# Weights of the last tiles copied by ScalarE from resident w1, exponentials of three routings as powers on GpSimd

**Profiler page.** The page is one execution under the profiler, slowest core; times in us unless marked ns, Lnnn a source line. Parts: engine busy times, 40 slices in busy tenths (PEclk is TensorE's granted clock), DMA queues, the critical chain, the costliest instruction groups (busy, mean ns, idle before and its releaser), DMA issues.

```text
span 545.3 us, 9877 instructions
## 1 busy us (share of the span) xinstructions
PE 487.2 (89%) x3280; PEld 301.5 (55%) x3280; DVE 414.4 (76%) x1419; ACT 347.3 (64%) x304; POOL 169.2 (31%) x119
## 2 busy tenths in 40 slices
PE   8898888668999899999989999999999999999930
PEld 6442223104454454546646546789987787788920
DVE  4999999899886899896988976584566676665400
ACT  1899999999999999999997998331111110111100
POOL 2000008150049361068271333054321221322332
PEclk9699999789999989999989999999999999999975
DMA  4104930046323157115184344837699669755322
GB/s 138 40 0 166 426 113 1 1 161 232 127 78 88 29 162 232 68 61 174 21 237 117 127 147 117 318 83 258 175 343 350 209 240 322 240 148 165 63 28 29
DMA packets 33081, 82.29 MB, mean 151 GB/s; under 512 B 4583, under 2 KB 25191, under 8 KB 26247
## 3 DMA queue, kind: packets, MB, share of 16 engines
q1 hardware_dynamic: 25200, 72.05, 37.0%
q0 software_dynamic: 7232, 9.59, 9.9%
q10 hardware_dynamic: 599, 0.02, 0.1%
HBM read 65.49 MB, written 16.16 MB: 150 GB/s over the span
## 4 chain that ended last, share of the span: by engine, by line
ACT 32%; DMA 28%; PE 22%; issue 6%; DVE 6%; POOL 5%; POOLq 0%; SPq 0%; DVEq 0%; ACTq 0%
ACT hbuf L773 26%; DMA out<-y_sb,meta 24%; PE rho L882 9%; PE h_ps L924 6%; PE y_bank L936 5%; ACT hbuf L779 5%; DMA out<-y_sb,late_id 4%; POOL hbuf L674 2%; POOL row_scratch L689 1%; PE misc L862 1%; POOL out L699 1%; DMA hgT<-in_x 1%; ACT hgT L805 1%; DVE rows L1178 1%; DVE hbuf L1115 1%
## 5 line engine op out<-in xcount | busy, mean ns | idle before, releaser
L773 ACT ACTIVATE hbuf<-hbuf 128x2048 f32<-128x2048 f32 (+3 forms) x160 | 248.5, 1610 | 16.6 <-DVE hbuf L1115 16.6
L1115 DVE TENSOR_SCALAR hbuf<-featT,txtb 128x512 f32<-128x512 f32 x514 | 221.7, 497 | 0.4
L882 PE MATMUL rho<-hbuf,wpad 128*32 128x512 f32 x1232 | 166.3, 627 | 24.1 <-ACT hbuf L779 12.5
L699 POOL DMA_INDIRECT out<-y_sb,meta x37 | 84.8, 2293 | 221.6 <-DVE y_sb L1340 131.9
L924 PEld LDWEIGHTS h_ps<-xsT,w_st 128*128 128x128 f32 x960 | 112.4, 194 | 29.4 <-issue 22.6
L924 PE MATMUL h_ps<-xsT,w_st 128*128 128x128 f32 x960 | 119.1, 281 | 4.9 <-DVE xsT L1309 2.4
L936 PE MATMUL y_bank<-w_sb,hgT 128*128 x512 | 120.7, 385 | 1.0 <-DVE y_sb L1340 0.8
L936 PEld LDWEIGHTS y_bank<-w_sb,hgT 128*128 128x128 f32 x512 | 93.9, 191 | 31.4 <-issue 20.7
L805 ACT ACTIVATE hgT<-h_ps 128x1024 f32<-128x1024 f32 x33 | 33.6, 1017 | 111.9 <-PE h_ps L924 111.8
L882 PEld LDWEIGHTS rho<-hbuf,wpad 128*32 128x32 f32 x1232 | 31.1, 111 | 110.7 <-ACT hbuf L773 40.8
L1315 DVE STREAM_TRANSPOSE xsT<-xs 32x64 f32<-32x64 f32 x272 | 64.1, 236 | 3.5
(11 more groups left out here) (174 smaller groups left out, 297.3 us busy)
## 6 DMA issues: line engine op xcount, KB each, us to landing
w_st<-in_w SPq DMA_DIRECT2D x30, 1024.0 KB, 5.1
hbuf<-in_w SPq DMA_DIRECT2D x15, 1024.0 KB, 8.5
w_sb<-in_w SPq DMA_DIRECT2D x8, 1024.0 KB, 13.3
row_scratch<-pad SPq DMA_DIRECT2D x33, 132.5 KB, 2.5
xs<-row_scratch SPq DMA_DIRECT2D x33, 132.5 KB, 4.9
x_res<-in_x SPq DMA_DIRECT2D x4, 512.0 KB, 5.9
out<-x_res SPq DMA_DIRECT2D x4, 512.0 KB, 5.0
hgT<-in_x SPq DMA_DIRECT2D x3, 512.0 KB, 4.0
```

What stands on the lines that cost most here:

```text
L699: g.indirect_dma_start(out=out, out_offset=bass.IndirectOffsetOnAxis(ap=meta[at, i % METAS, 0:1].bitcast(I32), axis=0), in_=y_sb[at, i % Y ...
L773: ins = s.activation(h, h, ACT.Tanh)
L882: ins = t.matmul(rho[q % 2][32 * j:32 * j + 32, :], wpad[:, c, 31 - r:63 - r], hbuf[:, k % HB, j, :], start=(k == 0), stop=(last and c == ...
L1115: ins = v.tensor_scalar(hbuf[:, k % HB, j:j + 1, :], featT[:, c, q:q + 1, :], txtb[:, c, bb, CG * r + j:CG * r + j + 1], None, ALU.add)
```

**Timings so far.**

| | before |
|---|---|
| time, median of 3 | 543.59 us |
| the profiled execution: time / span | 547.07 / 545.3 us |
| TensorE matmul busy | 487.2 us (89%) |
| VectorE busy | 414.4 us (76%) |
| ScalarE busy | 347.3 us (64%) |
| GpSimd busy | 169.2 us (31%) |
| TensorE from 400 to 500 us | busy throughout, clock 1.00 |
| DMA share, 400 to 420 / 500 to 520 us | 1.00 / 0.35 |
| chain that ended last | ScalarE 32%, DMA 28%, TensorE 22% |

**Computes.**

```python
def xattn(features, text, q_masks, Ws, W, w, b, Wcw, bcw, Wcb, bcb):   # 2 x 1024 rows, 77 texts, D = 256
    h = tanh((text @ Ws)[:, None, :, :] + (features @ W)[:, :, None, :] + b)
    att = softmax(h @ w + (1 - q_masks) * -1e30, axis=-1)              # over the 77 texts
    txt_h = att @ text
    return tanh(txt_h @ Wcw.T + bcw) * features + tanh(txt_h @ Wcb.T + bcb)

def ffn(x, router_w, w1, w2):                                         # 8 experts, 2 per token, H = 1024
    vals, idx = top_k(softmax(x @ router_w.T), 2)
    for e in range(8):
        out += sum(where(idx == e, vals, 0)) * (gelu(x @ w1[e].T) @ w2[e].T)
    return out

x = x + tanh(g_xattn) * xattn(layernorm(x), ...)
x = x + tanh(g_ffn) * ffn(layernorm(x), ...)
```

**Modification.** w1 of all eight experts is loaded once into hbuf as its buffers come free at the end of the attention. For the tail ScalarE copies each needed w1, and for a mixed tile also its second w2, from SBUF into one of three slots; the third slot is half of featT. Tiles 16 to 18 load their w1 into these slots by DMA. For the first three of the four routings the exponential over the scores (128x320) and that of the router (128x32) are taken by GpSimd as powers of e in its list of work; the fourth stays on ScalarE.

```diff
+JOBS = [(i, n) for i in range(SURE, NT) for n in range(PIECES + 1 if mixed(i) else 1)]
+def staged_in(i, n):
+    return (JOBS.index((i, n)) + 2) % 3
 def home(i):
-    return 2 + i - SURE + SPARE if SURE - SPARE <= i < SURE else i % 2
+    return i % 2 if i < 16 else (2, 0, 1)[i - 16]
...
+        euler = sb("euler", [P, TPQ * TP])
...
+            def keep_weights(*experts):
+                for e in experts:
+                    sp.wait_ge(h_used, NBLK * NQ - HB + e + 1)
+                    sp.dma_start(w1_all[:, e], w1[:, e]).then_inc(w1_all_in, 16)
...
+            keep_weights(0, 1, 2)
+            weights_of(15)
+            rows_of(17)
+            weights_of(16)
+            keep_weights(3, 4)
             rows_of(18)
+            weights_of(17)
+            keep_weights(5, 6)
+            weights_of(18)
+            keep_weights(7)
...
             def root(q):
+                if q < NQ - 1:
+                    pool.wait_ge(shifted_ok, q + 1)
+                    g.tensor_tensor(sc[:].rearrange("p n c -> p (n c)"), euler[:], sc[:].rearrange("p n c -> p (n c)"),
+                                    ALU.pow).then_inc(exp_ok, 1)
                 pool.wait_ge(var2_ok, q + 1)
...
             def scatter(q):
+                if q < NQ - 1:
+                    pool.wait_ge(pick_ok, q + 1)
+                    g.tensor_tensor(dl[:].rearrange("p n e -> p (n e)"), euler[:, 0:TPQ * E],
+                                    dl[:].rearrange("p n e -> p (n e)"), ALU.pow).then_inc(rexp_ok, 1)
...
             def settle(step, q):
+                if step in ("exp", "exp_router") and q < NQ - 1:
+                    return
...
+            def stage(job):
+                i, n = JOBS[job]
+                at = entry(i) + min(n, PIECES - 1)
+                act.wait_ge(table_ok, NQ)
+                e = act.value_load(tab_e[0:1, at:at + 1], min_val=0, max_val=E - 1)
+                user, part = freed_by(job)
+                if part < PIECES:
+                    act.wait_ge(h_ps_ok, user + 1)
+                else:
+                    act.wait_ge(y_ps_ok, user + 1)
+                if n < PIECES:
+                    act.wait_ge(w1_all_in, 16 * E)
+                    s.activation(weights_at(i, n), w1_all[:, bass.ds(e, 1)].rearrange("p o c m -> p (o c) m"),
+                                 ACT.Copy).then_inc(staged_ok, 1)
+                else:
+                    s.activation(weights_at(i, n), w2_sb[:, bass.ds(e, 1)].rearrange("p o c d -> p (o c) d"),
+                                 ACT.Copy).then_inc(staged_ok, 1)
...
             for i in range(SURE, NT):
                 gelu(i, i % 2)
+                stage_behind(i)
```

More of the change, by code:

```diff
@@ L78 @@
 NTAB = SURE + SPOTS
-SPARE = 3
 METAS = 8
@@ L99, in adds_to @@
     return 16 * (1 + sum(PIECES if mixed(j) else 1 for j in range(i + 1)))
-def kept_in(s, n):
-    return (SPARE + 3 * s + n) % HB
+JOBS = [(i, n) for i in range(SURE, NT) for n in range(PIECES + 1 if mixed(i) else 1)]
+def staged_in(i, n):
+    return (JOBS.index((i, n)) + 2) % 3
 def home(i):
-    return 2 + i - SURE + SPARE if SURE - SPARE <= i < SURE else i % 2
+    return i % 2 if i < 16 else (2, 0, 1)[i - 16]
 def same_home(i):
-    return [j for j in range(i) if not mixed(j) and home(j) == home(i)]
+    return [j for j in range(i) if home(j) == home(i)]
 def landed(i):
@@ L276, in flamingo_moe @@
         w1_all = hbuf[:].rearrange("p b (c u) m -> p b c (u m)", c=DC)
-        w2_all = hbuf[:].rearrange("p b j (h d) -> p b (j h) d", d=D)
+        w_slots = (w1_st[:, 0], w1_st[:, 1], featT[:, 1].rearrange("p (c u) m -> p c (u m)", c=DC))
         h_rows = featT[:, 0, 0:H // QT, :].rearrange("p a b -> p (a b)")
@@ L344, in flamingo_moe @@
         xs_in = [sem("xs_in" + str(n)) for n in range(4)]
-        w1_in = [sem("w1_in" + str(n)) for n in range(2 + SPARE)]
-        mixed_in = [sem("mixed_in" + str(n)) for n in range(MIXED)]
+        w1_in = [sem("w1_in" + str(n)) for n in range(3)]
+        w1_all_in = sem("w1_all_in")
+        staged_ok = sem("staged_ok")
         turned_ps_ok = sem("turned_ps_ok")
@@ L462, in y_at, with weights_at @@
             return misc[0][:, 0:D] if i == NT - 1 else y_ps
-        def w1_at(i):
-            return w1_st[:, i % 2] if home(i) < 2 else w1_all[:, home(i) - 2]
+        def weights_at(i, n):
+            place = w_slots[home(i) if i < SURE else staged_in(i, n)]
+            return place if n < PIECES else place.rearrange("p c (h d) -> p (c h) d", d=D)
         @block.sync
@@ L520, in weights_of @@
                     if home(i) >= 2:
-                        sp.wait_ge(h_used, NBLK * NQ - HB + home(i) - 1)
+                        sp.wait_ge(h_used, NBLK * NQ)
                     elif same_home(i):
                         sp.wait_ge(hg_ok, same_home(i)[-1] + 1)
-                    sp.dma_start(w1_at(i), w1[:, bass.ds(e, 1)].rearrange("p o c m -> p (o c) m")).then_inc(
+                    sp.dma_start(weights_at(i, 0), w1[:, bass.ds(e, 1)].rearrange("p o c m -> p (o c) m")).then_inc(
                         w1_in[home(i)], 16)
[L527 to L548, removed]
+            def keep_weights(*experts):
+                for e in experts:
+                    sp.wait_ge(h_used, NBLK * NQ - HB + e + 1)
+                    sp.dma_start(w1_all[:, e], w1[:, e]).then_inc(w1_all_in, 16)
             res_load(0)
@@ L589, in _ @@
             weights_of(14)
-            rows_of(16, 17)
-            weights_of(15, 16, 17, 18)
+            rows_of(16)
+            keep_weights(0, 1, 2)
[3 more added lines that the diff above has]
+            keep_weights(3, 4)
             rows_of(18)
+            weights_of(17)
+            keep_weights(5, 6)
+            weights_of(18)
+            keep_weights(7)
             pads(3)
             sp.wait_ge(table_ok, 3 + 1)
-            weights_of(19, 20)
             settled(3)
@@ L598, in _ @@
             x1_store(3)
[L599 to L626, removed]
+            rows_of(22, 23, 24, 25, 26, 27, 28, 29, 30, 31, 32, 33, 34, 35, 36)
         @block.gpsimd
@@ L631, in _ @@
             g.memset(negh[:], -0.5).then_inc(pool_const, 1)
+            g.memset(euler[:], 2.718281828459045)
             g.memset(ident[:], 0.0).then_inc(pool_const, 1)
@@ L811, in _, with freed_by, stage_behind @@
                         gelu(i, i % 2)
+            def freed_by(job):
+                if job < 3:
+                    return SURE - 3 + job, 0
+                return JOBS[job - 3]
+            def stage(job):
[15 more added lines that the diff above has]
+                                 ACT.Copy).then_inc(staged_ok, 1)
+            staged = []
+            def stage_behind(i):
+                while len(staged) < len(JOBS):
+                    user, part = freed_by(len(staged))
+                    if user > (i if part < PIECES else i - 1):
+                        return
+                    stage(len(staged))
+                    staged.append(i)
             for g in range(LAST, END):
@@ L816, in _ @@
                     gelu(i, i % 2)
+                    if i >= SURE - 2:
+                        stage_behind(i)
             for i in range(SURE, NT):
                 gelu(i, i % 2)
+                stage_behind(i)
         @block.tensor
@@ L917, in up @@
                     pe.wait_ge(xsT_ok, i + 1)
-                    pe.wait_ge(w1_in[home(i)], 16 * (len(same_home(i)) + 1))
+                    if i < SURE:
+                        pe.wait_ge(w1_in[home(i)], 16 * (len(same_home(i)) + 1))
+                    else:
+                        pe.wait_ge(staged_ok, JOBS.index((i, 0)) + 1)
                     if i:
@@ L923, in up @@
                         at = slice(k * P, (k + 1) * P)
-                        ins = t.matmul(h_ps[:, at], w1_at(i)[:, c, at], xsT[:, i % 2, c, :],
+                        ins = t.matmul(h_ps[:, at], weights_at(i, 0)[:, c, at], xsT[:, i % 2, c, :],
                                        start=(c == 0), stop=(c == DC - 1))
@@ L943, in up_mixed @@
                 pe.wait_ge(xsT_ok, i + 1)
-                pe.wait_ge(mixed_in[MIX.index(i)], 16 * (PIECES + 1))
+                pe.wait_ge(staged_ok, JOBS.index((i, PIECES - 1)) + 1)
                 pe.wait_ge(hg_ok, i)
@@ L950, in up_mixed @@
                             ins = t.matmul(h_ps[at, m * QT:(m + 1) * QT], xsT[:, i % 2, c, at],
-                                           w1_all[:, kept_in(MIX.index(i), n), c, m * QT:(m + 1) * QT],
+                                           weights_at(i, n)[:, c, m * QT:(m + 1) * QT],
                                            start=(c == 0), stop=(c == DC - 1), skip_group_check=True)
@@ L963, in down_mixed @@
                 expert(i)
+                pe.wait_ge(staged_ok, JOBS.index((i, PIECES)) + 1)
                 pe.wait_ge(turned_ok, 2 * (MIX.index(i) + 1))
@@ L969, in down_mixed @@
                     ins = t.matmul(y_ps[PIECE:P, :], hgT[:, i % 2, c, PIECE:P],
```

(2 more changed lines are left out.)

**Forecast.** The prediction took the serial chain of output additions, slowed by weight loads, to set the end, not TensorE. From 543.6 us it took 14 off for the tail and added 2 for the attention: 532 us, range 521 to 547.

**After the run.** New time over old: 1.292, so slower.

| | before | after |
|---|---|---|
| time, median of 4 runs | 543.85 us (543.12 to 545.93) | 703.18 us (702.40 to 704.37) |
| ratio, 95% interval | | 1.292 [1.288, 1.297] |
| span of the profiled execution | 545.3 us | 702.2 us |
| matmul / VectorE / ScalarE busy | 487.2 / 414.4 / 347.3 us | 491.6 / 414.3 / 388.1 us |
| GpSimd busy | 169.2 us | 344.3 us |

A forecast was written before the change was run, and what follows sets the result against it.

The forecast's parts named there:

- an estimate of 6 us: Attention, GpSimd: one power over 320 elements takes 6 us, assuming most of the 1.04 us for 4 elements is fixed.
- The rival that it named: Attention: power costs 50 ns per element, 16 us each; three routings lose 7 us each, about 552 us; slower: 0.21.
- the router's powers need no term of their own: Attention, GpSimd: the forecast priced only the 320-element power and gave the router's exponentials no cost.
- 5 us of sums in hand: Attention, third routing: VectorE gets exponentials some 8 us late, ScalarE has about 5 us in hand; attention 2 us longer in sum.
- the power queues behind GpSimd's earlier work: Attention, third routing: the power also waits behind an addition issued at 261.22, making VectorE's exponentials some 8 us late.
- ScalarE gains about 5 us per routing: Attention, three routings: each drops a 1.28 us table load, 0.47 exponential, 2.23 waiting and a load back.
- the chain of additions ends the kernel before: Tail: serial additions, not TensorE, set the end; without weight loads, 4.5 us each, the end comes some 14 us earlier.
- the copies fit on ScalarE and the eight loads land in time: Tail: copies of about 1.9 us beside a 1.0 Gelu fit under TensorE's 7.2 us per tile; loads land before tile 19.

**Why the prediction was wrong.**

The main cause of the measured time is the price of a power on GpSimd. The exponential over the scores of one routing, 128x320, took ScalarE 0.47 us and takes GpSimd 52 us; VectorE waits for it in a fixed order of work, ScalarE waits for VectorE and TensorE for ScalarE, so that three times 52 us are added nearly whole. VectorE's waits for these three were 160.4 us and for the three router exponentials 11.5 us, 171.9 together; the attention became 169.7 us longer. With the exponentials back on ScalarE and all else as in the change the kernel took 532.33 us; with the powers put alone into the kernel before it took 715.43. Powers of GpSimd for which nobody waited, 104 us in all, did not lengthen the kernel measurably (530.89 us).

**The step that failed: "an estimate of 6 us", resting on the assumption that most of the 1.04 us of a power of 4 columns is fixed.** The assumption was named as one that no row supports, and then the range, up to 547 us, and the chances were built as if its error had a bound. The measured price was 52 us, nine times the estimate. The trace after shows a straight line: 1.01 us for 4 columns, 5.53 for 32, 52.10 for 320. From the last two the slope is (52.10 - 5.53) / 288 = 0.162 us per column and the fixed part 5.53 - 32 x 0.162 = 0.36 us; the line gives 1.0 us for 4 columns and 26.2 for 160, and the run with half the columns measured 26.3. About two thirds of the 1 us for 4 columns are slope.

The profile of the kernel before did hold a warning. GpSimd's simplest instructions show how little need be fixed on that engine (timeline before, start us, us):

```profile
0.80 0.10 POOL L631 MEMSET negh<- 128x4 f32 x1 [0.29 <-POOLq L1409]
0.84 0.20 POOL L632 MEMSET ident<- 128x128 f32 x1
```

If a write of 4 columns takes 0.10 us, the power's 1.04 can hold up to 0.94 us of slope, 0.235 per column, 75 us for 320. Anything from about 1 us, if all of it is fixed, to 75 us per power was what the rows allowed; the prediction took 6 us as the likeliest case and 16 us as the worst. The rival that it named, a power of 16 us at 50 ns per element, was the right mechanism at a third of its price. Its sum was too small besides. It let each routing lose 7 us, and 552 us is 531.6 + 3 x 7; by its words (7 us each beyond what the tail gives back) it would be 543.6 + 21 = 565. As VectorE's waits are paid nearly in full, three powers of 16 us, with the router's powers at 11 and the tail's gain of 13, would have made 543.9 + 48 + 11 - 13 = 590 us, an estimate from the terms measured here.

The Trainium skill, in "GPSIMD Engine Reference", section 4.1 "Engine selection", sends elementwise work to VectorE and tells of a factor of about 2 for operations with two inputs. The direction agrees with this case, where a sum over 128x512 from one tensor takes GpSimd 2.26 us and VectorE 0.50; the factor does not carry over to a power, where the measured ratio between GpSimd's power and ScalarE's exponential is 52 / 0.47 = 111. The Trainium skill, "GPSIMD Engine Reference", section 3.1, "Elementwise — side-by-side cycle accounting", gives a two-input addition 2.6 cycles per element at 1.2 GHz, 2.2 ns, an estimate of 0.7 us for 320 columns from that page's figure; the power measured 162 ns per column.

**That the router's powers need no term of their own: wrong, by 11 us.** The sum priced only the power over the scores; those over the router's logits, 128x32, stood at nothing without a reason. They took 5.53 us each. With these three alone as powers and the weights copied, the kernel took 543.44 us, 11.1 more than with all exponentials on ScalarE, so that they ate most of what the copies gave.

**That a late power costs only what exceeds "5 us of sums in hand": wrong.** Next to nothing is in hand. The router's powers let VectorE wait only 3.8 us each, less than the 5 us that were to cover such a wait, and yet 11.1 of its 11.5 us in all came into the time. VectorE's gates and the sums of the blocks behind them stand in one fixed order, and so the sums came later by what VectorE had stood. That the power queues behind GpSimd's earlier work was right: in the three routings it started 0.6, 2.7 and 1.4 us after VectorE had run out of work, in the third of them behind an addition.

**That ScalarE gains about 5 us per routing: about half of that, and worthless here.** ScalarE's table loads fell from ten to six, 1.28 us each, and with them went six exponentials, three of 0.47 us and three of 0.23: 7.2 us for the three routings together. The wait of 2.23 us that the prediction counted for each stood in only one of them. The Trainium skill, "ScalarE: Activation LUTs", section "What ACT_TABLE_LOAD costs", states the same 1283 ns for the instruction, and the rows of this case agree. The saving sat beside standstills of 52 us.

**That the chain of additions ends the kernel before, and that without weight loads in the tail it ends 9 us behind the last product: right.** The forecast of this half was 531.6 us, a gain of some 12; the copies alone took 532.33, a gain of 12 to 15 us by the runs of the kernel before that one takes, so that the closeness of the number is in part luck. In that kernel the last product ended at 521.8 us, as before (522.6), and the span 9.0 us later in place of 22.7. The median time of an addition's DMA from issue to landing fell from 4.8 us in the tail before to 3.8 after, with 30.5 MB moved in the tail before and 5.9 MB after. Two readings were off without harm: TensorE's work in the tail begins at 385 us and not at 399, which gives the chain more room, and the longest wait for an addition was 9.26 us and not 8.80.

**That the copies fit on ScalarE and the eight loads land in time: right.** The copies took 1.90 us each. In the kernel with the whole change TensorE was busy 136.1 us in the tail where it had been 136.8, and the stretch between the attention and tile 19 became only 2.3 us longer.

**What to carry to other kernels.**

Before an operation moves to an engine at another width, look for its slope there: one small duration bounds it only after the fixed part is read off a trivial instruction of the same engine, and where the bound is wide the forecast must be, too. Where engines each run a fixed list with a serial exchange between them, do not count a wait of a few microseconds in that exchange as covered: here 11.1 of 11.5 us were paid. A serial chain of small DMAs behind the last product is worth checking at the end of any kernel; taking the bulk traffic out of its way gained 12 to 15 us here while TensorE's work stayed the same.

**What the runs showed of the hardware.**

GpSimd's power costs 0.36 us plus 0.162 us per column of 128 partitions, by the powers of 4 to 320 columns in the routings of the kernels above (1.01 us for 4 columns, 5.53 for 32, 26.3 for 160, 51.5 to 52.1 for 320). Four powers of 4 columns ahead of the routings took 1.04 to 1.26 us. The unused powers of 100, 120 and 80 columns, run beside a busy VectorE, took 18.4, 21.6 and 15.6 us where this line gives 16.5, 19.8 and 13.3; those of 96 and 200 columns lay on it (16.0 and 32.5 for 15.9 and 32.7). What makes some of them 2 us longer was not tested.

TensorE's granted clock was 0.56 in the 52 us of the first power, in which it was busy for 2.0 us, and 0.59 in the 18 us after, that is near the lower of its two levels (1.2 GHz of 2.4); from 165 to 233 us it was 0.97 again. Eight score products that take 1.06 us elsewhere took 1.94 us right behind the standstill. The attention was nevertheless longer by no more than VectorE's waits, 169.7 against 171.9 us, so the slow restart of TensorE does not show in the sum. A cost of a few us is not ruled out, as ScalarE had 7.2 us less to do in the same time.
